# The order of a fused layer's start, the lead of its row maxima, their row transfers, and the order of its last tiles

**Profiler page.** One profiled execution on the slowest core, in us unless ns is written; L12 is line 12 of the kernel. 1 busy time (PEld: TensorE's weight loads), 2 busy tenths in 40 slices (PEclk: granted clock), 3 DMA queues, 4 the chain that ended last, 5 costly groups with the idle time before them and its releaser, 6 DMA issues.

```text
span 259.0 us, 6616 instructions; the slowest of 8 cores (255.4 to 259.0 us)
## 1 busy us (share of the span) xinstructions
PE 233.6 (90%) x2561; PEld 155.9 (60%) x2561; DVE 168.2 (65%) x433; ACT 133.1 (51%) x219; POOL 79.2 (31%) x104
## 2 busy tenths in 40 slices
PE   0899999999899997787899888999999999899865
PEld 0787588888577774444445455665555554676543
DVE  3631331879547996367789999979889887322134
ACT  4485230123663746743427444585676666467820
POOL 4001000000041457948968623362221221112200
PEclk9999999999999999999979999999999999999967
DMA  6999970000000826505504424000000000000011
GB/s 175 275 325 225 288 277 32 12 0 0 4 0 21 232 53 178 127 3 152 155 4 106 128 79 104 5 3 3 1 3 3 3 3 3 1 3 4 1 43 41
DMA packets 21121, 19.89 MB, mean 77 GB/s; under 512 B 8034, under 2 KB 20066, under 8 KB 20962
## 3 DMA queue, kind: packets, MB, share of 16 engines
q1 hardware_dynamic: 21018, 19.45, 27.0%
q10 hardware_dynamic: 72, 0.00, 0.0%
HBM read 10.37 MB, written 0.52 MB: 42 GB/s over the span
## 4 chain that ended last, share of the span: by engine, by line
PE 61%; DVE 22%; ACT 7%; issue 4%; DMA 3%; POOL 1%; SPq 0%; POOLq 0%; DVEq 0%; ACTq 0%
PE ps L940 11%; PE ps L1076 11%; PE ps L1092 10%; DVE pm L774 10%; PE ps L1020 10%; PE ps L1102 3%; PE ps L922 3%; PE ps L1155 3%; DMA x<-in_x 3%; PE ps L1116 3%; DVE region_p L739 2%; PE ps L993 1%; DVE ps L771 1%; ACT xn L495 1%; DVE region_p L751 1%
## 5 line engine op out<-in xcount | busy, mean ns | idle before, releaser
L643 ACT ACTIVATE region_p<-ps 128x1024 f32<-128x1024 f32 (+3 forms) x96 | 69.1, 772 | 46.7 <-PE ps L1076 46.6
L774 DVE TENSOR_REDUCE pm<-ps 128x1 f32<-128x512 f32 (+2 forms) x128 | 76.2, 633 | 14.3 <-PE ps L1020 11.5
L1020 PE MATMUL ps<-region_k,qst 96*32 96x512 bf16 (+3 forms) x640 | 49.7, 357 | 8.0 <-DVE pm L774 5.8
L446 POOL TENSOR_TENSOR region_p<-region_p,seen 128x128 int32<-128x128 int32 x64 | 28.6, 456 | 77.5 <-ACT region_p L643 77.2
L1092 PE MATMUL ps<-region_p,vu 128*17 128x256 f32 (+7 forms) x768 | 39.0, 322 | 0.5 <-ACT region_p L643 0.4
L1076 PE MATMUL ps<-qst,region_k 98*128 98x256 bf16 (+7 forms) x384 | 38.4, 242 | 0.5 <-ACT region_p L643 0.4
L1076 PEld LDWEIGHTS ps<-qst,region_k 98*128 98x128 bf16 x384 | 29.6, 97 | 12.4 <-issue 4.9
L1020 PEld LDWEIGHTS ps<-region_k,qst 96*32 96x32 bf16 x640 | 14.4, 95 | 26.5 <-DVE pm L774 15.6
L1092 PEld LDWEIGHTS ps<-region_p,vu 128*17 128x17 f32 x768 | 20.1, 98 | 16.3 <-issue 1.9
L399 POOL TENSOR_TENSOR region_p<-region_p,region_r 128x1024 f32<-128x1024 f32 x4 | 9.4, 2361 | 40.2 <-ACT region_p L512 40.2
L940 PE MATMUL ps<-wqkvo,region_t 128*128 128x256 f32 x80 | 20.9, 401 | 0.4 <-DVE region_t L799 0.4
(11 more groups left out here) (125 smaller groups left out, 286.5 us busy)
## 6 DMA issues: line engine op xcount, KB each, us to landing
region_k<-hml SPq DMA_DIRECT2D x24, 256.0 KB, 3.2
region_r<-in_rope SPq DMA_DIRECT2D x1, 2048.0 KB, 17.8
x<-in_x SPq DMA_DIRECT2D x3, 512.0 KB, 8.5
qst<-hml SPq DMA_DIRECT2D x24, 64.0 KB, 2.8
region_k<-in_wvT_a SPq DMA_DIRECT2D x1, 1024.0 KB, 13.7
region_k<-in_wkT_a SPq DMA_DIRECT2D x1, 1024.0 KB, 15.7
region_k<-in_woT_a SPq DMA_DIRECT2D x1, 1024.0 KB, 19.1
region_k<-in_wq_a SPq DMA_DIRECT2D x4, 256.0 KB, 11.0
```

Of the source, the lines that this page charges most:

```text
L446: pool.tensor_tensor(tile, tile, seen[:, :].unsqueeze(1).to_broadcast([P, HG, OT]), ALU.mult).then_inc(hid_ok, 1)
L643: act.activation(prob[:, s % SLOTS_P, :, off:], ps[:, bank:bank + 2, :].rearrange("p b (h t) -> p (b h) t", t=QB)[:, :, off:], ACT.Exp, sc ...
L774: dve.tensor_reduce(to, bank[:, 0:keys], AX.X, ALU.max).then_inc(mx_done, 1)
L1020: last = pe.matmul(ps[h * COLS:(h + 1) * COLS, bank, 0:keys], qst[0:KROWS, u * HG + h, (j * GT + a) * OT:(j * GT + a + 1) * OT], kst[0:KRO ...
```

**Starting point.**

| what | before |
|---|---|
| runs | 261.36 us median of 3 (260.7 to 263.65) |
| profiled execution | 260.9 us; span 259.0 us on the slowest core (core 3) |
| spans of the 8 cores | 255.4 to 259.0 us, granted clock 0.979 (core 3) to 1.000 |
| busy on core 3 | TensorE 233.6 us (90%), VectorE 168.2, ScalarE 133.1, GpSimd 79.2 |
| chain that ended last | TensorE 61%, VectorE 22%, ScalarE 7%, issue 4%, DMA 3% |
| granted clock in 40 slices | full, but for tenths 7 at 129.5 to 136 us and 6 and 7 in the last two slices |
| issues of maxima rows by SyncE | 28, 604 ns each |

**Task.**

```python
x = x + linear_attention(layernorm(x))      # 16 heads of 64: q @ (k^T v) / 8, then W_o; no softmax
x = x + ffn(layernorm(x))                   # one 256x256 product, plus pooled @ disha
x = x + attn_b(layernorm(x))                # 16 heads of 16, rope, causal softmax, w_o and bias
x = x + ffn(layernorm(x))
```

**Patch.** The order of some work of the start changes (ScalarE's third norm, its table load, VectorE's shuffle, TensorE's early maxima). The lead of the second half's blocks is 6 steps instead of 8. The rows of the maxima are issued by two engines, two rows each: ScalarE and SyncE for the first block, SyncE and GpSimd for the second half's. Behind the last step TensorE runs idle transposes, three times four, whose result nothing reads, and the last tiles take another order.

```diff
 ROOM = 0
-CLOSING = {("ctx", 0): -7, ("wo", 0): -4, ("turn", 0): -3, ("ffn", 0): 1, ("ctx", 1): 4, ("wo", 1): 6, ("turn", 1): 8}
-FIRST_TILE = {FIRST_STEP[-1] - 6: ("wo", 0), FIRST_STEP[-1] - 1: ("ffn", 0)}
-MAX_LEAD = [0, 6] + [8] * (len(BLOCKS) - 2)
+IDLE_TURNS = 4
+CLOSING = {("ctx", 0): -7, ("wo", 0): -3, ("turn", 0): -2, ("ffn", 0): 1, ("ctx", 1): 4, ("wo", 1): 6, ("turn", 1): 8}
+FIRST_TILE = {FIRST_STEP[-1] - 5: ("wo", 0), FIRST_STEP[-1] - 1: ("ffn", 0)}
+MAX_LEAD = [0, 6, 8, 8] + [6] * UNITS
 MAXIMA_END = [FIRST_STEP[n] - lead for n, lead in enumerate(MAX_LEAD)]
...
         sem(n) for n in ("mx_ok", "mx_done", "nm_ok", "high_ok", "m_first", "m_in"))
+    m_pool = sem("m_pool")
     sc_ok, p_ok, hid_ok, pv_ok, o_done, rec_ok = (sem(n) for n in ("sc_ok", "p_ok", "hid_ok", "pv_ok", "o_done", "rec_ok"))
...
             half, u = BLOCKS[n]
-            for h in range(HG):
+            for h in range(HG if n < UNITS else 2):
                 sp.dma_start(qst[KROWS:SROWS, u * HG + h, half * QB:(half + 1) * QB],
...
                 for blk in range(NPROD):
+                    if (g, p, blk) == (2, 0, 3):
+                        sp.wait_ge(mx_done, MAX_INDEX["rows", 0] + 1)
+                        for h in range(2, HG):
+                            sp.dma_start(qst[KROWS:SROWS, h, 0:QB], m_row[:, 0, h * OT:(h + 1) * OT]).then_inc(m_first, 16)
                     rows = slice(blk, KROWS, NPROD)
...
+        def maxima_rows(n):
+            pool.wait_ge(mx_done, MAX_INDEX["rows", n] + 1)
+            half, u = BLOCKS[n]
+            for h in range(2, HG):
+                pool.dma_start(qst[KROWS:SROWS, u * HG + h, half * QB:(half + 1) * QB],
+                               m_row[:, n, h * OT:(h + 1) * OT]).then_inc(m_pool, 16)
         pool.wait_ge(seen_ok, 1)
         for s in range(len(STEPS)):
+            if s - 2 in MAXIMA_END[UNITS:]:
+                maxima_rows(MAXIMA_END.index(s - 2))
             if s == FIRST_STEP[UNITS]:
...
             e = LN[3, g]
-            deviation(e)
             act.wait_ge(nb_ok, GROUPS + g + 1)
...
         deviation(LN[2, 2])
+        deviation(LN[3, 0])
         third_norm(0)
...
         deviation(LN[2, 3])
+        deviation(LN[3, 1])
         third_norm(1)
...
         queries(1)
+        deviation(LN[3, 2])
         third_norm(2)
...
         keys(2)
+        deviation(LN[3, 3])
         middle(1)
+        third_norm(3)
         queries(2)
-        third_norm(3)
-        act.activation(sd[:, CLOSE, 1:2], eps[:, :], ACT.Exp).then_inc(table_ok, 1)
         turned_third(3)
         values(2)
+        act.activation(sd[:, CLOSE, 1:2], eps[:, :], ACT.Exp).then_inc(table_ok, 1)
         keys(3)
...
         act.wait_ge(mx_done, MAX_INDEX["rows", 0] + 1)
-        for h in range(HG):
+        for h in range(2):
             act.dma_start(qst[KROWS:SROWS, h, 0:QB], m_row[:, 0, h * OT:(h + 1) * OT]).then_inc(m_first, 16)
...
         dve.wait_ge(const_ok, CONSTS)
-        for item in EARLY[:2]:
+        for item in EARLY:
             bank_of_maxima(item)
         swapped(2)
-        for item in EARLY[2:]:
-            bank_of_maxima(item)
         for item in FIRST:
...
         bank_of_maxima(("rows", 0))
+        for item in SECOND[:2]:
+            bank_of_maxima(item)
         swapped(3)
-        for item in SECOND:
+        for item in SECOND[2:]:
             bank_of_maxima(item)
...
-        dve.wait_ge(wo_ok, 1)
+        for t in range(2):
+            dve.wait_ge(wo_ok, t + 1)
+            dve.tensor_tensor(xo[:, 2 + t, :], ps[:, TB + t, t * D:(t + 1) * D], xo[:, 2 + t, :], ALU.add).then_inc(x3_ok, 1)
+        dve.wait_ge(x3_ok, 2)
+        for j in range(2, 4):
+            dve.bn_stats(st[:, CLOSE, j, :], xo[:, j, :]).then_inc(stats, 1)
+        dve.wait_ge(wo_ok, 3)
         for t in range(2):
             to = x3T[:, :, QB + t * P:QB + (t + 1) * P]
-            dve.tensor_tensor(to, ps[:, TB, :].rearrange("p (c t) -> p c t", c=KC)[:, :, t * P:(t + 1) * P], to,
+            dve.tensor_tensor(to, ps[:, OV, :].rearrange("p (c t) -> p c t", c=KC)[:, :, t * P:(t + 1) * P], to,
                               ALU.add).then_inc(x3_ok, 1)
-        dve.wait_ge(wo_ok, 2)
-        dve.tensor_tensor(xo[:, 2:4, :], ps[:, TB + 1, :].rearrange("p (t d) -> p t d", t=2), xo[:, 2:4, :], ALU.add).then_inc(x3_ok, 1)
-        dve.wait_ge(x3_ok, 3)
-        statistics(CLOSE, lambda j: xo[:, j, :], range(2, 4), CLOSE * GT + 2)
+        aggregate(CLOSE, range(2, 4), CLOSE * GT + 2)
         finish(1, lambda t: ps[:, MB + t, t * D:(t + 1) * D])
...
         pe.wait_ge(hide_ok, 1)
-        for n in range(3, KQ_ITEMS):
-            for item in EARLY[2 * n - 6:2 * n - 4]:
-                bank_of_maxima(item)
-            keys_queries_values(2, (n,))
+        for item in EARLY[:2]:
+            bank_of_maxima(item)
+        keys_queries_values(2, (3,))
+        for item in EARLY[2:]:
+            bank_of_maxima(item)
         turn_third(3)
+        keys_queries_values(2, (4,))
         for n in range(3):
...
                 bank_of_maxima(item)
-        keys_queries_values(3, (3,), [("rows", 0)])
-        for item in SECOND[:3]:
+        keys_queries_values(3, (3,), [("rows", 0)] + SECOND[:2])
+        for item in SECOND[2:4]:
             bank_of_maxima(item)
-        keys_queries_values(3, (4,), SECOND[3:5])
-        for item in SECOND[5:]:
+        keys_queries_values(3, (4,))
+        for item in SECOND[4:]:
             bank_of_maxima(item)
...
                 else:
-                    pe.wait_ge(m_in, 16 * HG * n)
+                    rows_of_pool = max(0, n - UNITS + 1)
+                    pe.wait_ge(m_in, 16 * (HG * n - 2 * rows_of_pool))
+                    if rows_of_pool:
+                        pe.wait_ge(m_pool, 16 * 2 * rows_of_pool)
                 if n == UNITS:
...
                 first_tile(FIRST_TILE[s + 1])
+        def idle_turns():
+            for _ in range(IDLE_TURNS):
+                pe.transpose(ps[:, 1, 0:P], ident[:, :], ident[:, :])
         for s in range(len(STEPS) - PV_LAG, len(STEPS)):
             weigh(s)
+        idle_turns()
         bank_of_maxima(("back", len(BLOCKS) - 1))
+        idle_turns()
...
         transposes(0, 1, lambda j: vals[:, j, :], range(KC - 1, KC)).then_inc(c_tr, 1)
+        idle_turns()
         pe.wait_ge(c_sb, 1)
+        for t in range(2):
+            token_major(2 + t, TB + t, ctxT, wo, range(KC - 1, KC)).then_inc(wo_ok, 1)
         for c in range(KC):
-            last = pe.matmul(ps[:, TB, c * QB:(c + 1) * QB], wo[:, KC - 1, c * P:(c + 1) * P], ctxT[:, KC - 1, QB:],
+            last = pe.matmul(ps[:, OV, c * QB:(c + 1) * QB], wo[:, KC - 1, c * P:(c + 1) * P], ctxT[:, KC - 1, QB:],
                              start=True, stop=True)
         last.then_inc(wo_ok, 1)
-        for j in range(2, 4):
-            last = token_major(j, TB + 1, ctxT, wo, range(KC - 1, KC))
-        last.then_inc(wo_ok, 1)
-        for j in range(2, 4):
-            pe.wait_ge(x3_ok, j - 1)
-            token_major(j, MB + j % 2, x3T, weff).then_inc(ff_ok, 1)
+        for t in range(2):
+            pe.wait_ge(x3_ok, 3 + t)
+            token_major(2 + t, MB + t, x3T, weff).then_inc(ff_ok, 1)
 # ---- launch: the cores' inputs, and their outputs joined ----
```

**Estimate beforehand.** From 105 us TensorE was taken to do most of the work, with three stretches bound otherwise (VectorE in the middle); 1.5 + 0.7 + 1.3 + 0.5 = 4.0 us off 261.36 gave 257.4 us, range 254.6 to 260.9.

**After the run.** Faster: a run takes 0.5% less time than it did.

| what | before | after |
|---|---|---|
| median of 22 runs each | 261.36 us | 259.88 us |
| ratio | 1 | 0.995, 95% interval 0.9927 to 0.9972 |
| profiled execution, span of its slowest core | 260.9 us, 259.0 us (core 3) | 259.96 us, 258.2 us (core 6) |
| spans of the 8 cores | 255.4 to 259.0 us | 255.0 to 258.2 us |

The ratios leave out executions in which cores of a whole die ran long at a lower clock, of after seven of the 22 (273.8 to 288.9 us, two to six cores at 0.83 to 0.91), and the other 15 have a median of 259.66 us. Faster, by 0.5%, where 1.5% was forecast.

What follows compares the result with a forecast made beforehand.

Steps and rivals of the forecast that it cites:

- The start makes the scores 1.5 us earlier: Start: TensorE's 1.40 us wait for the bank's eviction goes, so the scores start some 1.5 us earlier.
- The shorter lead gives 0.7 us in the middle: Middle, 140 to 160 us, VectorE-bound: six steps spread the second half's maxima two steps further; 0.7 of 2.6 us counted.
- The row issue split between SyncE and GpSimd pays for the shorter lead: Middle: two rows each by SyncE and GpSimd halve an issue of about 2.4 us, paying for the shorter lead.
- the way to slower: GpSimd held by row wait and issues, low-clock transposes, start giving only 1.5 us: 264.1 us; slower by over 1% 0.05.
- The end gives 1.3 us, of the 2.2 that a held clock would save: End: full clock would save 2.2 us on three TensorE runs; idle transposes may come too late, so 1.3 us.
- 0.5 us for a fall near 130 us: Slowest core's clock dip near 130 us, which fewer TensorE waits might spare: 0.5 us.

Runs made afterwards that it cites:

- the kernel with the new end alone: Kernel of before plus only the three times four idle transposes and the new order of the last tiles: 260.13 us against 260.73, ratio 0.9963.

**Why the prediction was too large.**

The forecast was 4.0 us off 261.36; measured were 1.3 by the ratio (0.5%), 1.5 by the medians. **The main cause: where the kernel before lost time on its slowest cores to a lower TensorE clock at the end, the changed one loses as much to it at the start.** The shorter lead, which cost 1.0 us on every core, is the other part. Before, five of eight cores showed 1.2 GHz in the last 12 us, and from the evicted context to the last output that VectorE adds up the four that fell nowhere else took 6.9 us (median), the cores at full clock 5.3. After, no core did, but four showed it at 110 to 116 us, and from group 3's first keys to the first block's rows those took 13.0 us, the others 11.3. The metric is the slowest core, and that was one with a lower clock in 27 of 27 executions before and in 14 of 15 after. The gain that is left shows in the cores that had lost most: in these executions 62 of 216 cores before had a mean clock below 0.99 and a median span of 258.6 us; after, none of 120 had, and those with a fall took 257.4 us, against 255.7 before and 255.6 after at full clock. With eight idle transposes put on TensorE in the wait at 108 us, and nothing else altered, all 32 cores of four executions kept the full clock and the time was 257.9 us, ratio 0.989 where the change has 0.995.

- *The start makes the scores 1.5 us earlier.* By a core at full clock this was right: 1.4 us to the first exponential. On the cores that fell it came 0.2 us later than before. Not foreseen was what came next in line. The keys of group 3, the last group, came 2.3 us earlier, into a wait for the stacked parts of group 1, whose chain (GpSimd's third part, then a transfer that took 4.07 us) had not moved. 1.1 us went there, and this wait (1.24 us, with another of 0.64 behind it) is where the clock fell. This is the step that failed: it took the wait for the eviction as the only thing that held TensorE.
- *The shorter lead gives 0.7 us in the middle.* This step failed as well. The stretch to block 4 did lose 0.6 us. But the maxima that leave it have to go somewhere: block 6 got 18 tiles instead of 15 and took 23.4 us instead of 21.8, 0.6 of it more busy time and the rest idle time, in waits for VectorE between the maxima, the rows and the output projection that lie there. With the lead of eight steps and the old places of the closing items put back, and nothing else, block 6 took 21.8 us again and full-clock cores took 0.7 us less from the first key product to the end. The step counted what left a stretch that VectorE bounds and not what arrived in one that TensorE bounds; by the stretches the term is +1.0 us, not -0.7.
- *The row issue split between SyncE and GpSimd pays for the shorter lead.* In neither kernel's list of waits does a score wait for a row's transfer; whether one would with the shorter lead and no split, no run shows. GpSimd's own issues, feared as the way to slower, held little up: blocks 4 and 5 took 37.1 us instead of 37.0.
- *The end gives 1.3 us, of the 2.2 that a held clock would save.* The clock was held on every profiled core, and this is what the measured gain is made of: without the idle transposes the rest of the change took 261.1 us, ratio 1.0016. It is worth 1.5 us (median) where the clock had fallen and nothing elsewhere, since the new order took 5.3 us as the old one did. So the number was near by luck: it was cut from 2.2 for transposes that come too late, and they came in time, but a held clock is worth 1.5 us, not 2.2.
- *0.5 us for a fall near 130 us.* That fall was on one core of eight, where it cost 1.1 us. Fewer waits of TensorE were hoped to spare it; instead the clock fell at the start, on four cores.

The Trainium skill's page "TensorE: Matmul & The Clock Gate", section "Part 1: The HAM clock gate", says that the gate sets the clock by how busy TensorE has been recently, and in another sentence that the moment of the transition differs between runs. The traces agree with the first in that the 0.50 stretch follows the waits and is gone when they are filled. With the second they agree in that, with the same program, four of eight cores had it, from 110.2 to 112.1 us on, and four had not.

Open: the length of the waits does not decide. The kernel before had two at nearly the same place, here on its core 3, and none of its cores fell behind them:

```profile
108.07 1.96 PE L993 MATMUL ps<-region_t,wqkvo 128*128 128x512 f32 x4 [1.40 <-ACT vu L520]
...
111.15 0.51 PE L1020 MATMUL ps<-region_k,qst 96*32 96x512 bf16 x8 [0.68 <-DVE pm L774]
```

After, the wait for the transfer was 0.89 to 1.24 us on the cores that fell and 0.85 to 1.34 on those that did not. One thing that differs between the kernels is the work between the two waits, 2.4 us of matmuls before and 0.6 after. That this is the reason, no run shows, nor where the clock falls in the unprofiled executions of the kernel with the new end alone. A kernel in which the transfers of group 1 land earlier was not tried.

**What to carry to other kernels.**

On several cores the time is that of the slowest, so list span and granted clock of every core first and compare full-clock cores with full-clock cores: here that shows 0.5 us of work where the ratio of all executions shows 1.3. A wait that is taken away uncovers the next one, and a wait of TensorE can cost more than its length; where it can't be removed, harmless matmuls in it may hold the clock. When work is moved out of a stretch bound by one engine, add its price where it arrives.

**What the runs showed of the hardware that was not expected.**

- Eight idle 128x128 transposes (1.04 us) in a wait made the kernel 0.6% faster by the ratios (0.995 to 0.989), some 1.6 us, with the work as long as without them (186.2 us from the first key product to the end): the fall they prevented made four matmul passes of 512 columns take 3.45 us instead of 1.98.
- Twelve idle transposes behind the last step, about 0.6 us for each four, cost nothing measurable: from the last weighting to the evicted context 2.6 us with and without them.
- Of the cores of one execution, running one program, some have the fall and some not, and it is not the same cores in the next: in 15 executions of the changed kernel 59 of 120 cores had the full clock throughout. Waits of TensorE of the same length (0.89 us on core 1, which fell, and on core 5, which did not) end either way.
